# A decoder layer with every engine's instruction order laid out anew

## The chip, the cores and the metric

One core of one Trainium2 chip runs the whole layer. The metric is device time in microseconds. Five engines work side by side, each through its own list in program order: TensorE (PE), VectorE (DVE), ScalarE (ACT), GpSimd (POOL), and SyncE (SP), which only issues transfers here. An instruction that waits for a semaphore holds back all that stands behind it on its engine.

## The reference, cut to what matters

```python
x = x + gelu(layernorm(x) @ ((w1.T @ w2.T) * sparse_mask) + b2)     # "attn": erf gelu
x = x + matmul(fake_quant(layernorm(x)), fake_quant(ctx))           # "xattn"
x = x + layernorm(x) @ weight.T + bias (+ a LoRA term)              # "ffn"
# x: 2 x 512 x 1024 f32; ctx: 2 x 1024 x 1024; w1, w2, mask, weight: 1024 x 1024
# fake_quant(v): q = clip(round(v / s + z), 0, 255); (q - z) * s
```

The mask is a band: the matrix product w1.T @ w2.T is kept within 72 columns of each diagonal block. For the start indices that are given no batch uses LoRA.

## The kernel before, in words

The rows of x are eight tiles of 128 rows (numbers 0 to 7, `ntiles`), and every product runs in single precision split in two: an operand is stored as a high part (`..._hi`, rounded by ScalarE) and a low part (`..._lo`, the rest, by VectorE or GpSimd), and each product is three matmuls (hi·hi, hi·lo, lo·hi, the `PASSES`).

*Front.* Eight tiles of w2 (512 KB each) land in `raw`, are transposed by TensorE into a pair of PSUM banks (L616, eight transposes of 128 by 128), and leave as `wt_hi` (ScalarE, L947, two halves) and `wt_lo` (VectorE, L1209). Eight blocks of w1 land in the space of the later context codes, tile `q`; `w1_hi` (ScalarE, L966) and `w1_lo` (GpSimd, L1568) split each into one of three buffers, so a block's split waits until an earlier attention block has read its buffer (`W1_BUFFER`). TensorE's `attn_block(s)` (L634, 24 matmuls) forms the columns of block s inside its window of 272 (at the two ends 200); VectorE multiplies by the mask piece (`attn_mask`, L1277), ScalarE and GpSimd split the product again (`attn_hi`, `attn_lo`). `attn_block(s)` waits for the low halves of w2 tile s+1 and of w1 block s, and for the mask product of block s-2. VectorE's `constants()` (25 small steps, L1164 to L1195) makes the scales from six small loads that `spread_row` (a matmul) has spread over the partitions; `bias_rows()` follows.

*Tiles of x.* For each tile: statistics (L1234, L1237), a reciprocal root by GpSimd (L1555, L1557), normalise (L1241), transpose, split, `mix` (the masked product, L750 and L774), gelu (L980), add; statistics again, codes (`quantiser` on GpSimd, `quantiser_input` on ScalarE, `quantise` on VectorE), `transpose_q`, `xattn` (L800) against the context codes (`ctx_scale`, L955, then `round_codes`, L205), add; statistics, normalise, transpose, split, `ffn` in two halves (L869), add, store. Meanwhile the eight tiles of `weight` take w2's place in `wt_hi` and `wt_lo` (`weight_transposes`, `weight_hi`, `weight_lo`). The first steps are an order written out by hand for each engine (`first_steps`); from tile 3 on, `step(i, b)` is the same for each tile.

*Banks.* Transposed tiles go to bank pair `tb`, or to `fb` or `xb` where `FB_GROUPS` and `XB_GROUPS` say so. A transpose waits for the low halves of the tile that had the same pair before.

*End.* The kernel also proves that the mask has nothing outside its windows: ScalarE sums what lies outside (`mask_count`, L1042, eight times, over the mask loaded once more by `mask_whole`), VectorE adds up (L1262), TensorE brings the sum to one number (`outside_windows`, L642) between the two halves of the last ffn, VectorE writes a flag (L1268), and each engine branches on it; SyncE stores the last tile in two halves (L576). ScalarE also seeds each ffn's banks with the bias (`seed_fb`, L1023).

Of the kernel before, what the change touches and what calls it, by code (L numbers as in the profile page):

```python
# [50 lines left out]
def decoder_layer(nc, x, ctx_in, w1, w2, b2, mask, s1, z1, s2, z2, weight, bias, lora_a, lora_b, lora_start, out):  # L51
# [27 lines left out]
    with ExitStack() as ctx:  # L79
# [291 lines left out]
        FB_GROUPS = [("w2", 0), ("w2", 2), ("w2", 5), ("ln1", 0), ("w", 2), ("ln1", 1), ("w", 5), ("w", 6)]  # L371
        XB_GROUPS = [("w", 0), ("w", 4)]
# [41 lines left out]
        def _(sp):  # L414
            def program(general):
# [44 lines left out]

                w2_tile(0)
                w1_block(0)
                w2_tile(1)
                w2_tile(2)
                w1_block(1)
                w2_tile(3)
                x_load(0)
                w1_block(2)
                mask_block(0)
                w1_block(3)  # L470
                w2_tile(4)
                w2_tile(5)
                mask_block(1)
                w1_block(4)
                ctx_tile(0)
                mask_block(2)
                w1_block(5)
                w2_tile(6)
                w2_tile(7)
                ctx_tile(1)  # L480
                mask_block(3)
                w1_block(6)
                mask_block(4)
                w1_block(7)
                mask_block(5)
                ctx_tile(2)
                ctx_tile(3)
                x_load(1)
                mask_block(6)
                weight_tile(0)  # L490
                mask_block(7)
                ctx_tile(4)
                weight_tile(1)
                weight_tile(2)
# [28 lines left out]
                def first_steps():  # L523
                    stage_dense(0)
                    weight_tile(3)
                    x2_load()
                    ctx_tile(5)
                    weight_tile(4)
                    ctx_tile(6)
                    weight_tile(5)  # L530
                    stage_dense(1)
                    weight_tile(6)
                    ctx_tile(7)
# [3 lines left out]
                    weight_tile(7)  # L537
                    stage_dense(2)
# [4 lines left out]
                    b2_load()  # L543
# [25 lines left out]
                def step(i, b):  # L569
                    if below(i, ntiles):  # L570
                        stage_dense(i)
                    if isinstance(i, int) and i == STEPS - 1:
                        for h in range(2):
                            cols = slice(h * half, (h + 1) * half)
                            sp.wait_ge(out_done, 2 * i + h - 1)
                            sp.dma_start(of[i - 2][:, cols], xt[:, (i - 2) % XR, cols]).then_inc(stored, 16)  # L576
# [15 lines left out]
            with sp.If(special > 0):  # L592
                sp.wait_ge(stored, 16 * (STEPS - 1))
# [8 lines left out]
            with sp.Else():  # L602
                sp.wait_ge(stored, 16 * (STEPS - 1))
# [3 lines left out]
        def _(pe):  # L607
            def program(general):
# [61 lines left out]
                w2_transposes(1)  # L670
                w2_transposes(2)
                spread_row()
# [5 lines left out]
                w2_transposes(5)  # L678
                attn_block(3)
                w2_transposes(6)  # L680
# [197 lines left out]
                def first_steps():  # L878
# [6 lines left out]
                    load_registers()  # L885
# [4 lines left out]
                    ln1_transposes(2)  # L890
                    xattn(0, 0)
# [41 lines left out]
        def _(act):  # L933
            def program(general):
# [94 lines left out]
                def w2_hi(n):  # L1029
                    hi_parts(wt_hi(n), g_w2(n))  # L1030
# [14 lines left out]
                def first_steps():  # L1045
                    w1_hi(0)
                    w2_hi(0)
                    w2_hi(1)
                    w1_hi(1)
# [5 lines left out]
                    w2_hi(4)  # L1055
                    attn_hi(1)
                    w1_hi(4)
                    w2_hi(5)
                    attn_hi(2)
                    ctx_scale(0)  # L1060
                    w1_hi(5)
                    w2_hi(6)
                    attn_hi(3)
                    w1_hi(6)
# [3 lines left out]
                    ctx_scale(2)  # L1068
                    ctx_scale(3)
                    attn_hi(4)  # L1070
                    attn_hi(5)
                    ln1_hi(0)
                    ctx_scale(4)
                    attn_hi(6)
                    weight_hi(0)
# [6 lines left out]
                    ln1_hi(1)  # L1082
                    weight_hi(3)
                    weight_hi(4)
                    weight_hi(5)
                    ctx_scale(6)
                    quantiser_input(0)
                    ctx_scale(7)
# [5 lines left out]
                    weight_hi(6)  # L1094
                    weight_hi(7)
                    quantiser_input(1)
                    ctx_scale(9)
                    gelu_half(2, 0)
                    q1t_copy(1)
                    gelu_half(2, 1)  # L1100
                    ln3_hi(0)
                    seed_fb(0, 0)
                    ctx_scale(10)
                    seed_fb(0, 1)
                    quantiser_input(2)
                    ctx_scale(11)
                    ctx_scale(12)
                    q1t_copy(2)
                    seed_fb(1, 0)
# [551 lines left out]
```

## Time and profile before

| | us |
|---|---|
| median of 3 runs | 224.32 (224.13 to 224.8) |
| profiled execution | 223.84 |
| its span, first to last instruction | 222.0 |
| busy in the span: TensorE / VectorE / ScalarE / GpSimd | 206.7 / 146.7 / 112.8 / 65.5 |

The span is the stretch that the profile covers; 1.84 us lie around it. Busy shares are means over stages with different limits, so the timelines and the chain of waits are read by stage. A timeline row gives the start, the time, the engine, the line, the operation, its output and inputs, and in brackets the idle time before it with what ended it. Ends of matmuls are modelled.

### The profile page before, as it was taken

To read this page: it belongs to the slowest core of one execution; us is meant where nothing else is said; L and a number is where in the kernel's file an instruction comes from. 1 tells how busy PE (TensorE), PEld (TensorE's weight loads), DVE (VectorE), ACT (ScalarE), POOL (GpSimd) and SP (SyncE) were. 2 spreads that over 40 slices of the span, in tenths; PEclk is the share of its full clock that TensorE was granted. 3 is DMA by queue.
4 is the path that set the end of the run, shared out by engine and by line. 5 is a ranking of instruction groups with operands and counts; after the bars stand their busy time and mean duration, and the time that the engine had idled before them with its cause. 6 is when DMAs were issued, how large, how long until landed. Compare 5 with 4: busy or idle time off the path is not lost.

```text
span 222.0 us, 3683 instructions
## 1 busy us (share of the span) xinstructions
PE 206.7 (93%) x1276; PEld 170.8 (77%) x1276; DVE 146.7 (66%) x258; ACT 112.8 (51%) x184; POOL 65.5 (29%) x114
## 2 busy tenths in 40 slices
PE   2799778999999999999999999999999999999991
PEld 2699778999868688788688869877886887688770
DVE  0489996899999987877677737756773762552011
ACT  2673637979978666434542454143333404561800
POOL 6477665859365332013002201300130020010000
PEclk9999999999999999999999999999999999999998
DMA  6999999569930552540040022003101640274211
GB/s 219 387 378 375 396 386 392 214 228 419 356 136 3 178 200 94 205 177 0 33 159 0 0 94 96 0 0 125 63 0 52 231 192 1 94 224 156 94 53 53
DMA packets 18002, 35.90 MB, mean 162 GB/s; under 512 B 1212, under 2 KB 10428, under 8 KB 17982
## 3 DMA queue, kind: packets, MB, share of 16 engines
q1 hardware_dynamic: 17968, 35.65, 44.0%
q8 instruction: 10, 0.16, 0.3%
q14 instruction: 10, 0.08, 0.1%
q10 hardware_dynamic: 14, 0.00, 0.0%
HBM read 31.45 MB, written 4.19 MB: 161 GB/s over the span
## 4 chain that ended last, share of the span: by engine, by line
PE 68%; DVE 17%; DMA 3%; issue 3%; ACT 3%; POOL 2%; SPq 1%; DVEq 0%; POOLq 0%; ACTq 0%
PE fb L869 37%; PE xb L800 11%; PE yb L774 8%; PE tb L616 6%; DVE wt_lo L1209 5%; PE yb L634 4%; DMA q<-in_L_attn_w 3%; DVE bn L1234 2%; ACT attn_f L1042 2%; DVE ln L1241 1%; POOL q L205 1%; PE xb L788 1%; DVE brow L1201 1%; DVE q L205 1%; DVE lsel L1189 1%
## 5 line engine op out<-in xcount | busy, mean ns | idle before, releaser
L869 PE MATMUL fb<-wt_hi,lnw 128*128 128x512 f32 x256 | 83.9, 397 | 0.0
L869 PEld LDWEIGHTS fb<-wt_hi,lnw 128*128 128x128 f32 x256 | 48.1, 188 | 9.9
L869 PE MATMUL fb<-wt_lo,lnw 128*128 128x512 f32 x128 | 49.9, 390 | 0.0
L1555 POOL TENSOR_TENSOR veps<-mv,powc 128x1 f32<-128x1 f32 x24 | 4.9, 203 | 106.2 <-DVE mv L1237 105.9
L1234 DVE BATCH_NORM_STATS2 bn<-xt 128x6 f32<-128x512 f32 (+1 forms) x48 | 30.8, 683 | 2.0 <-issue 0.7
L774 PE MATMUL yb<-attn_hi,lnw 128*128 128x200 f32 (+2 forms) x160 | 30.5, 284 | 0.0
L800 PE MATMUL xb<-q,q1t 128*128 128x512 bf16 x128 | 30.0, 379 | 0.2 <-ACT q1t L1006 0.2
L869 PEld LDWEIGHTS fb<-wt_lo,lnw 128*128 128x128 f32 x128 | 24.1, 188 | 4.5
L774 PEld LDWEIGHTS yb<-attn_hi,lnw 128*128 128x128 f32 x160 | 25.5, 190 | 0.6
L1209 DVE TENSOR_TENSOR lnw<-tb,lnw 128x512 fp32r<-128x512 f32 x28 | 18.0, 686 | 11.7 <-ACT lnw L947 11.7
L947 ACT ACTIVATE lnw<-tb 128x512 fp32r<-128x512 f32 x28 | 15.2, 595 | 19.9 <-PE tb L616 19.9
L1434 DVE TENSOR_TENSOR xt<-fb,xt 128x512 f32<-128x512 f32 (+1 forms) x16 | 11.0, 685 | 20.1 <-PE fb L869 20.1
L634 PE MATMUL yb<-wt_hi,lnw 128*128 128x272 f32 (+1 forms) x112 | 21.7, 289 | 2.1 <-DVE wt_lo L1209 1.1
L1000 ACT ACTIVATE fbuf<-xt,qs 128x1024 uint8<-128x1024 f32 (+1 forms) x8 | 10.0, 1244 | 25.2 <-POOL qs L1587 25.2
L800 PEld LDWEIGHTS xb<-q,q1t 128*128 128x128 bf16 x128 | 12.0, 98 | 13.7 <-ACT q1t L1006 1.8
L774 PE MATMUL yb<-attn_lo,lnw 128*128 128x200 f32 (+2 forms) x80 | 22.4, 280 | 0.0
L1241 DVE TENSOR_SCALAR ln<-xt,mv,rstd 128x1024 f32<-128x1024 f32 (+1 forms) x16 | 13.7, 859 | 10.1 <-POOL rstd L1557 10.1
L634 PEld LDWEIGHTS yb<-wt_hi,lnw 128*128 128x128 f32 x112 | 17.8, 189 | 2.6 <-issue 2.6
L1568 POOL TENSOR_TENSOR lnw<-q,lnw 128x1024 fp32r<-128x1024 f32 x7 | 16.9, 2407 | 8.9 <-ACT lnw L966 8.9
L980 ACT ACTIVATE fbuf<-yb 128x512 f32<-128x512 f32 x16 | 9.5, 596 | 17.1 <-PE yb L774 17.1
L634 PE MATMUL yb<-wt_lo,lnw 128*128 128x272 f32 (+1 forms) x56 | 15.9, 284 | 0.0
L774 PEld LDWEIGHTS yb<-attn_lo,lnw 128*128 128x128 f32 x80 | 15.2, 190 | 0.4
(108 smaller groups left out, 315.6 us busy)
## 6 DMA issues: line engine op xcount, KB each, us to landing
craw<-in_ctx SPq DMA_DIRECT2D x10, 512.0 KB, 4.5
raw<-in_L_attn_w SPq DMA_DIRECT2D x8, 512.0 KB, 6.9
q<-in_L_attn_w SPq DMA_DIRECT2D x8, 512.0 KB, 7.4
xt<-in_x SPq DMA_DIRECT2D x8, 512.0 KB, 4.6
raw<-in_L_ffn_weight SPq DMA_DIRECT2D x8, 512.0 KB, 7.5
out<-xt SPq DMA_DIRECT2D x7, 512.0 KB, 2.6
q<-in_ctx SPq DMA_DIRECT2D x6, 512.0 KB, 5.9
raw<-in_L_attn_sparse_mask SPq DMA_DIRECT2D x4, 512.0 KB, 4.2
```

The lines of the kernel that those rows point to most:

```text
L616: last = pe.transpose(banks(g)[h][:, k * P:(k + 1) * P], src[:, (h * kh + k) * P:(h * kh + k + 1) * P], ident[:, :])
L634: last = pe.matmul(yb[p][:, 0:w], hi_lo[a][:, k, :], wt[b][:, k, w0:w0 + w], start=(k == 0 and n == 0), stop=(k == ktiles - 1 and n == 2))
L774: last = pe.matmul(yb[h][:, a - h * half:b - h * half], ln1t[:, l, s, :], attn[r][:, s, a - w0:b - w0], start=False, stop=(final and m == ...
L800: return pe.matmul(xb[h][:, :], q1t[:, k, :], q2[:, b * ktiles + k, h * half:(h + 1) * half], start=(k == 0), stop=(k == ktiles - 1), skip ...
L869: last = pe.matmul(fb[h][:, :], ln3_buffer(i)[:, l, k, :], wt[r][:, k, cols], start=False, stop=(k == ktiles - 1 and m == 2), skip_group_c ...
L947: act.activation(dst(h), banks(g)[h][:, :].rearrange("p (k c) -> p k c", c=P), ACT.Copy).then_inc(hi_done, 1)
L1000: act.activation(q8, xt[:, i % XR, :], ACT.Identity, bias=qs[:, 2:3], scale=qs[:, 0:1]).then_inc(v_done, 1)
L1209: dve.tensor_tensor(dst(h), banks(g)[h][:, :].rearrange("p (k c) -> p k c", c=P), src_hi(h).bitcast(F32), ALU.subtract).then_inc(lo_done, 1)
L1234: dve.bn_stats(bn[:, n, 6 * h:6 * h + 6], xt[:, i % XR, h * half:(h + 1) * half]).then_inc(bn_done[n], 1)
L1241: return dve.tensor_scalar(dst, xt[:, i % XR, :], mv[:, n, 0:1], rstd[:, n:n + 1], ALU.subtract, ALU.mult)
L1434: dve.tensor_tensor(xt[:, t % XR, cols], fb[h][:, :], xt[:, t % XR, cols], ALU.add).then_inc(out_done, 1)
L1568: pool.tensor_tensor(w1_split(s)[1], w1_all[:, s, :, :], w1_split(s)[0].bitcast(F32), ALU.subtract).then_inc(w1lo_done, 1)
```

## The change

No computation changes; the order does, and with it some bank pairs and two places at the end. Core of the diff (old lines with -, new with +; for SyncE and VectorE the new order stands whole up to the point where it joins the old one):

```diff
-        FB_GROUPS = [("w2", 0), ("w2", 2), ("w2", 5), ("ln1", 0), ("w", 2), ("ln1", 1), ("w", 5), ("w", 6)]
-        XB_GROUPS = [("w", 0), ("w", 4)]
+        FB_GROUPS = [("w2", 0), ("w2", 2), ("w2", 4), ("w2", 5), ("w", 2), ("w", 5), ("w", 6)]
+        XB_GROUPS = [("w", 1), ("ln1", 1), ("w", 4)]
 # SyncE: the last store is a function; its second half stands in both arms of the branch
+            def last_store(h):
+                cols = slice(h * half, (h + 1) * half)
+                sp.wait_ge(out_done, 2 * ntiles + 1 + h)
+                sp.dma_start(of[ntiles - 1][:, cols], xt[:, (ntiles - 1) % XR, cols]).then_inc(stored, 16)
...
             sp.wait_ge(flags_ready, 1)
             special = sp.value_load(flags[0:1, 0:1], min_val=0, max_val=1)
             with sp.If(special > 0):
+                last_store(1)
...
             with sp.Else():
+                last_store(1)
                 sp.wait_ge(stored, 16 * (STEPS - 1))
 # SyncE: the loads, new order
+  w1_block(0) w2_tile(0) w2_tile(1) w1_block(1) w2_tile(2) w2_tile(3) ctx_tile(0) w2_tile(4) w1_block(2) w2_tile(5)
+  mask_block(0) w1_block(3) mask_block(1) w2_tile(6) w1_block(4) mask_block(2) x_load(0) w1_block(5) mask_block(3)
+  w1_block(6) w2_tile(7) mask_block(4) mask_block(5) ctx_tile(1) ctx_tile(2) w1_block(7) x_load(1) mask_block(6)
+  ctx_tile(3) mask_block(7) ctx_tile(4) weight_tile(0..2) weight_tile(3) ctx_tile(5) x2_load ctx_tile(6)
+  weight_tile(4) weight_tile(5) ctx_tile(7) weight_tile(6) weight_tile(7) b2_load bias_load load_x(3) ctx_tile(8) ...
 # SyncE before: w2 0, w1 0, w2 1, w2 2, w1 1, w2 3, x 0, w1 2, mask 0, w1 3, w2 4, w2 5, mask 1, w1 4, ctx 0, ...
 # TensorE
                 w2_transposes(1)
+                spread_row()
                 w2_transposes(2)
-                spread_row()
...
                 w2_transposes(5)
+                w2_transposes(6)
                 attn_block(3)
-                w2_transposes(6)
...
                     ffn(0, 0, range(4, 8))
+                    ln1_transposes(3)
+                    ffn(0, 1, range(6))
                     transpose_q(2)
-                    ffn(0, 1, range(6))
                     ffn(0, 1, range(6, 8))
-                    ln1_transposes(3)
 # ScalarE, step(i, b): counts ahead of the second seed
                         ln3_hi(i - 1)
-                        for h in range(2):
-                            seed_fb(i - 1, h)
-                    if isinstance(i, int) and ntiles - 1 <= i <= ntiles and not general:
-                        for s in range(4 * (i - ntiles + 1), 4 * (i - ntiles + 1) + 4):
-                            mask_count(s)
+                        seed_fb(i - 1, 0)
+                        if isinstance(i, int) and ntiles - 1 <= i <= ntiles and not general:
+                            for s in range(4 * (i - ntiles + 1), 4 * (i - ntiles + 1) + 4):
+                                mask_count(s)
+                        seed_fb(i - 1, 1)
 # ScalarE, front, new order
+  w1_hi(0) w2_hi(0) w1_hi(1) w2_hi(1) w2_hi(2) w2_hi(3) w1_hi(2) attn_hi(0) w1_hi(3) w2_hi(4) w1_hi(4) ctx_scale(0)
+  w2_hi(5) attn_hi(1) attn_hi(2) w1_hi(5) w2_hi(6) w1_hi(6) attn_hi(3) w2_hi(7) ctx_scale(1) w1_hi(7) ctx_scale(2)
+  attn_hi(4) ctx_scale(3) ln1_hi(0) ctx_scale(4) attn_hi(5) weight_hi(0) attn_hi(6) weight_hi(1) attn_hi(7) weight_hi(2)
 # VectorE, front, new order
+  row_ints w2_lo(0) w2_lo(1) w2_lo(2) constants w2_lo(3) attn_mask(0) bias_rows w2_lo(4) attn_mask(1) ln1_stats(0)
+  attn_mask(2) w2_lo(5) attn_mask(3) w2_lo(6) ln1_normalised(0) attn_mask(4) w2_lo(7) round_codes(0) ln1_stats(1)
+  attn_mask(5) round_codes(1) ln_lo(ln1 0) ln1_normalised(1) attn_mask(6) round_codes(3) attn_mask(7)
 # VectorE before: w2_lo(0) w2_lo(1) row_ints w2_lo(2) ln1_stats(0) w2_lo(3) attn_mask(0) constants attn_mask(1)
 #   w2_lo(4) attn_mask(2) bias_rows w2_lo(5) round_codes(0) ln1_normalised(0) w2_lo(6) attn_mask(3) ...
 # GpSimd, front, new order
+  w1_lo(0) w1_lo(1) w1_lo(2) attn_lo(0) w1_lo(3) w1_lo(4) attn_lo(1) rsqrt_of(0, 0) attn_lo(2) w1_lo(5) w1_lo(6)
+  attn_lo(3) w1_lo(7) rsqrt_of(0, 1) attn_lo(4..7) round_codes(2) ...
```

VectorE's and ScalarE's steps for tiles 0 to 2 of x change places too: on VectorE, tile 2's `quantise` now stands behind `x2_stats(1)`, `output(0, 0)` and `round_codes(11)`, and `ln1_normalised(3)` ahead of `x1_stats(2)`; on ScalarE `seed_yb(3, ...)` stands ahead of `seed_fb(0, 1)` and `ln1_hi(3)`.

## Rows read from the trace of the kernel before

**Rows 1.** The page, busy tenths of TensorE in 40 slices of 5.55 us

```profile
PE   2799778999999999999999999999999999999991
```

**Rows 2.** Timeline of TensorE, 0 to 45 us (start us, us, operation [idle before, releaser])

```profile
4.37 1.94 PE L616 MATMUL fb<-ident,raw 128*128 128x128 f32 x8 [4.37 <-POOL ln L1530]
...
11.87 1.28 PE L616 MATMUL tb<-ident,raw 128*128 128x128 f32 x8
...
24.73 0.36 PE L634 MATMUL yb<-wt_hi,lnw 128*128 128x272 f32 x1 [1.13 <-DVE wt_lo L1209]
...
29.86 0.37 PE L634 MATMUL yb<-wt_hi,lnw 128*128 128x272 f32 x1 [1.01 <-issue]
...
34.06 1.16 PE L616 MATMUL tb<-ident,raw 128*128 128x128 f32 x8 [0.95 <-DVE wt_lo L1209]
...
35.00 0.37 PE L634 MATMUL yb<-wt_hi,lnw 128*128 128x272 f32 x1
...
44.75 1.04 PE L616 MATMUL xb<-ident,raw 128*128 128x128 f32 x8
```

**Rows 3.** Timeline of TensorE, 47 to 73 us

```profile
47.29 0.47 PE L750 MATMUL yb<-brow,pick 128*128 128x512 f32 x1
...
72.75 2.54 PE L800 MATMUL xb<-q,q1t 128*128 128x512 bf16 x11
```

**Rows 4.** Timeline of VectorE, 10 to 29 us

```profile
10.98 0.15 DVE L1158 CAST row<-row_i 1x4 f32<-1x4 int32 x1
...
13.29 1.28 DVE L1234 BATCH_NORM_STATS2 bn<-xt 128x6 f32<-128x512 f32 x2
...
16.23 0.15 DVE L1164 COPY ld<-xb 128x4 f32<-128x4 f32 x1
...
20.32 2.18 DVE L1189 TENSOR_SCALAR lsel<-lsel 128x2 f32<-128x2 f32 x1
...
22.95 0.14 DVE L1195 TENSOR_TENSOR flags<-nnz 1x1 int32<-1x1 f32 x1
...
25.11 2.62 DVE L1201 CAST brow<-ln 2x512 fp32r<-2x512 f32 x1
...
28.47 1.29 DVE L1209 TENSOR_TENSOR wt_lo<-fb,wt_hi 128x512 fp32r<-128x512 f32 x2
```

**Rows 5.** Timeline of GpSimd, 20 to 36 us

```profile
20.08 2.39 POOL L1568 TENSOR_TENSOR lnw<-q,lnw 128x1024 fp32r<-128x1024 f32 x1 [1.36 <-ACT lnw L966]
...
31.54 1.23 POOL L1563 TENSOR_TENSOR attn_lo<-attn_f,attn_hi 128x272 fp32r<-128x272 f32 x1
...
35.40 0.78 POOL L1563 TENSOR_TENSOR attn_lo<-attn_f,attn_hi 128x272 fp32r<-128x272 f32 x1 [2.63 <-ACT attn_hi L974]
```

**Rows 6.** Timeline of ScalarE, 5 to 28 us

```profile
5.76 1.06 ACT L966 ACTIVATE lnw<-q 128x1024 fp32r<-128x1024 f32 x1 [1.54 <-DMA q<-in_L_attn_w]
...
26.03 1.24 ACT L955 ACTIVATE craw<-craw,ld,cst 128x1024 uint8<-128x1024 f32 x1
```

**Rows 7.** Busy time by stretch: engines, granted clock, share and GB/s of the loads

```profile
33.00:38.00 5.00, 4.05 (x33) 3.86 (x33) 3.07 (x7) 3.11 (x5) 2.43 (x2) 1.00 1.03 388
```

**Rows 8.** Tile q, which holds w1's blocks, 0 to 75 us: time to landing

```profile
DMA to landing us min/median/max: 4.3/6.8/9.3
```

**Rows 9.** Timelines of ScalarE, VectorE and TensorE from 205 us; SP's own waits

```profile
205.92 0.60 ACT L1023 ACTIVATE fb<-raw 128x512 f32<-128x512 f32 x1 [5.04 <-DVE xt L1434]
...
211.06 0.17 DVE L1262 TENSOR_REDUCE nnz_d<-nnz 128x1 f32<-128x20 f32 x1 [5.18 <-ACT attn_f L1042]
...
211.38 0.19 PE L642 MATMUL xb<-ones,nnz_d 128*1 128x1 f32 x2 [0.79 <-DVE nnz_d L1262]
...
SPq L602 <- DMA out<-xt: 1.9, 1, 1.9
```

**Rows 10.** Chain of waits, from 199 us (start us, us, what)

```profile
199.70 5.47 PE fb L869 x24
...
211.57 5.72 PE fb L869 x24
```

More of the change, by code:

```diff
@@ L523, in first_steps @@
                 def first_steps():
+                    weight_tile(0)
+                    weight_tile(1)
+                    weight_tile(2)
                     stage_dense(0)
                     weight_tile(3)
+                    ctx_tile(5)
                     x2_load()
-                    ctx_tile(5)
+                    ctx_tile(6)
                     weight_tile(4)
-                    ctx_tile(6)
                     weight_tile(5)
                     stage_dense(1)
+                    ctx_tile(7)
                     weight_tile(6)
-                    ctx_tile(7)
+                    weight_tile(7)
+                    stage_dense(2)
+                    b2_load()
                     bias_load()
@@ L572, in step @@
                     if isinstance(i, int) and i == STEPS - 1:
-                        for h in range(2):
-                            cols = slice(h * half, (h + 1) * half)
-                            sp.wait_ge(out_done, 2 * i + h - 1)
-                            sp.dma_start(of[i - 2][:, cols], xt[:, (i - 2) % XR, cols]).then_inc(stored, 16)
+                        last_store(0)
                         if general:
+                            last_store(1)
                             sp.wait_ge(stored, 16 * (STEPS - 1))
@@ L602, in _ @@
             with sp.Else():
+                last_store(1)
                 sp.wait_ge(stored, 16 * (STEPS - 1))
@@ L1325, in program @@
                         dve.nop()
+                w2_lo(4)
+                attn_mask(1)
+                ln1_stats(0)
+                attn_mask(2)
+                w2_lo(5)
+                attn_mask(3)
+                w2_lo(6)
+                ln1_normalised(0)
+                attn_mask(4)
+                w2_lo(7)
+                round_codes(dve, 0)
+                ln1_stats(1)
                 attn_mask(5)
-                ln1_stats(1)
+                round_codes(dve, 1)
+                ln_lo(ln1t, g_ln1(0))
+                ln1_normalised(1)
+                attn_mask(6)
                 round_codes(dve, 3)
-                ln_lo(ln1t, g_ln1(0))
-                attn_mask(6)
                 attn_mask(7)
@@ L1467, in first_steps @@
                     round_codes(dve, 8)
+                    round_codes(dve, 9)
                     ln_lo(ln3t, g_ln3(0))
+                    ln1_stats(3)
+                    x2_half(1, 0)
+                    x2_half(1, 1)
                     adapters(0)
-                    round_codes(dve, 9)
+                    round_codes(dve, 10)
+                    ln1_normalised(3)
                     x1_stats(2)
-                    ln1_stats(3)
-                    round_codes(dve, 10)
-                    x2_half(1, 0)
-                    quantise(2)
-                    x2_half(1, 1)
-                    round_codes(dve, 11)
                     x2_stats(1)
                     output(0, 0)
-                    ln1_normalised(3)
+                    round_codes(dve, 11)
+                    quantise(2)
+                    ln_lo(ln1t, g_ln1(3))
+                    ln3_tile(1)
                     round_codes(dve, 12)
-                    ln3_tile(1)
                     output(0, 1)
-                    ln_lo(ln1t, g_ln1(3))
                     round_codes(dve, 13)
@@ L1596, in first_steps @@
                     w1_lo(3)
+                    w1_lo(4)
                     attn_lo(1)
-                    w1_lo(4)
+                    rsqrt_of(0, 0)
+                    attn_lo(2)
                     w1_lo(5)
-                    attn_lo(2)
+                    w1_lo(6)
                     attn_lo(3)
-                    w1_lo(6)
                     w1_lo(7)
+                    rsqrt_of(0, 1)
                     attn_lo(4)
                     attn_lo(5)
-                    rsqrt_of(0, 1)
                     attn_lo(6)
```

95 lines of the change are left out of this document (37 added, 58 removed).

## The prediction

> **What bounds the kernel now.** I read the page's slices first. TensorE's line [rows 1] is at 9 tenths from the eighth slice (38.9 us) to the last but one; before that it reads 2, 7, 9, 9, 7, 7, 8. So whatever a new order can win lies in the first 39 us or in the last slices. Between them TensorE is the bound, and a start earlier by some time is an end earlier by the same time, if nobody else falls behind.
>
> TensorE's timeline of the front [rows 2] says what the holes are. The first weight tile is transposed at 4.37 us and takes 1.94 us; one of eight transposes takes 0.85 us later on (three tiles between 44.75 and 47.29 us [rows 2, 3]). The fourth tile comes at 11.87 us, the first attention block at about 12.9. Then three holes: 1.13 us before block 3 (24.73), 1.01 before block 4 (29.86), 0.95 before tile 7 (34.06). From 35.00 to 44.75 us two blocks, a transpose and a last block follow with no hole.
>
> VectorE's timeline [rows 4] says where the three holes come from. A step with one tensor takes some 0.15 us when small, but L1189 took 2.18 us, L1201 2.62. GpSimd's timeline [rows 5] has an operation of 2.4 us over the first of them: it began at 20.08, and L1189, begun at 20.32, ended at 22.50, as GpSimd did. The low halves of w2 (L1209, 1.29 us a tile [rows 4]) queue behind them, and TensorE waits for these.
>
> **The Trainium skill on this.** The page "SBUF — State Buffer", section "Who interferes with whom", gives these two engines one shared pair of ports, which the instruction that starts first holds for its whole length. The trace agrees (20.08 to 22.50 us, above). The rule cuts both ways, which speaks against the change: it is a rival below.
>
> **The change, part by part.** I lay the new order out by hand, with durations of this trace: a hi step of ScalarE 1.06 us, a scaling 1.24 [rows 6], a lo tile of VectorE 1.29, statistics 1.5 with their last step, a mask product 0.4 [rows 4], a w1 low half of GpSimd 2.4, an attention low half 0.8 [rows 5], a block 3.0 (the first and last 2.8), a tile 0.85 to 0.9.
>
> *Loads.* The queue is full to 38 us (388 GB/s [rows 7]), 1.35 us for 512 KB and 0.36 us for a mask piece. The same six tiles stand first in both orders, so the sixth lands at 11.8 as before, and the n-th, with m masks ahead, at 11.8 + 1.35(n-6) + 0.36m. That gives w1 block 2 (n=9) 15.9, w1 block 4 (n=13, m=2) 22.0, x tile 0 (n=14, m=3) 23.7, weight tile 2 (n=26, m=8) 41.7.
>
> *The first 20 us.* w1 block 0 goes first, so w2 tile 0 is the second to land: 5.8 (the second landed at 5.76 [rows 6]). TensorE starts 1.4 us later, but this is not lost: tile 3 cannot come before 11.8 in either order. It ends at 12.7, block 0 runs 12.7 to 15.5, block 1 to 18.5 (block 0 began at 12.9 before). The spread row, now ahead of tile 2, hangs on six small loads; the trace shows no landing of them, only that the step that needs them ran at 10.98 [rows 4]. If they land by 7.8 it costs nothing, which I take, since they are issued by 2.7 us; at 11 it costs 1.1. A second unknown is whether tiles 2 and 3 run at the slow rate of the start: 0 to +1.3 us; I take 0, since before the change tile 3 was fast after two tiles in a row, and here tiles 0 and 1 run in a row from 5.8 to 9.7.
>
> constants() took from 16.23 to 23.09 us [rows 4]; less 2.0 at L1189 and 1.7 of the same kind ahead of it, it is 3.1 us. It now starts at 13.1, behind lo 2, while GpSimd has nothing (w1 low half 1 ends at 12.5, number 2 waits for w1 block 2, 15.9 + 1.06). So it ends at 16.2, lo 3 at 17.5. Block 2 waits for w1 low half 2: 17.0 + 2.4 = 19.5.
>
> *The three holes.* bias_rows() falls at 17.8 beside that low half and so isn't kept clear of it; it ends at 21.0, lo 4 at 22.3, just ahead of TensorE (block 2 ends at 22.5). Tiles 5 and 6 follow, block 3 at 24.25. On VectorE the statistics of x tile 0 wait for 23.7, end at 25.2, mask 2 at 25.6, lo 5 at 26.9 (its hi step at 23.1 + 1.24 + 1.06 = 25.4). w1 low half 4 ends at 25.6. So block 4 starts when block 3 ends, 27.25 (29.86 before). Then w1 hi 5, which needs block 3's buffer, 27.3 to 28.4, its low half to 30.9; tile 7 runs 30.25 to 31.1, and block 5 starts at 31.1 (35.00 before). From here the 9.75 us of the same work follow (35.00 to 44.75): w1 low halves 6 and 7 are ready at 33.9 and 37.8, ahead of 35.0 and 38.0. Block 7 ends at 40.85: 3.9 us earlier.
>
> *From 41 to 90 us.* Weight tile 2 (landing 41.7) is wanted at 42.6; mix 0 starts at 43.5 (47.29 before [rows 3]). ln1 tile 1 now shares bank pair xb with weight tile 4, which therefore waits for the low halves of ln1: gelu ends at 48.15, hi at 49.2, lo half at 49.65, where TensorE is free at 49.2; 0.45 us is lost. mix 1 starts at 51.5. The statistics of x1 end at 51.7, and by the same steps as before the codes are there 4.15 us later, 55.85: TensorE, free at 55.5, waits 0.35 us. The first xattn is at 57.75, mix 2 at 63.0, the second xattn, which waits 0.35 us for ln3, at 69.2: 3.55 us ahead of the 72.75 [rows 3]. In what follows, to mix 3, each wait is met with over 1 us to spare (the tightest: codes 2 at 81.6, wanted at 83.1), though ten steps change places. I carry 3.6 us.
>
> *The tail.* ffn 7's first half ends at 210.59; the one-column product of L642 waits 0.79 us for the mask sums (211.06), which wait for counts that ScalarE begins only after the last seed [rows 9]. That seed stood idle 5.04 us. In the new order four counts (4.5 us, from that seed's end at 206.5 to 211.0) lie in this idle time: 200.9 to 205.4, and the seed still starts at 205.9. The sums come at 206.1 and L642 at once. The four counts before the seed of ffn 6 end 2 us ahead of its use. The chain of waits [rows 10] gives the last half 5.72 us and the half that ends at 205.17 5.47, so 0.25 comes on top of 0.72 (0.79 less what the product itself takes): 0.95 us together.
>
> *SyncE's branch.* Before the change SP, having issued the last store, still waited 1.9 us for it to land (L602 [rows 9]); the branch was hidden by that. Moved ahead, it lies under ffn 7's second half, since the flag is there as that half begins. Worth 0; bounds: 0 as hidden, 0.3 if part of the 1.9 is not the store.
>
> **The sum.** 3.6 + 0.95 + 0 = 4.55 us. The profiled execution took 223.84 us with a span of 222.0, so 219.3 on its own scale. It lies 0.48 under the median of 224.32, which gives 219.8; I say 219.7.
>
> **Rivals.**
>
> *A. The lock turns round.* GpSimd's low halves become what TensorE waits for (block 5 has 0.2 us to spare), and a one-tensor step that begins first holds GpSimd. For it: an attention low half took 1.23 us at 31.54 beside VectorE's steps and 0.78 at 35.40 [rows 5], 0.45 us more; and my layout still has one-tensor steps beside long ones (17.8, 30.2, 33.5, 36.3), so the change only partly does what it says. Two to four such meetings on the chain through w1's buffers: 0.9 to 1.8 us, 220.6 to 221.5. By the same rule of the Trainium skill ("SBUF — State Buffer", "Who interferes with whom") each meeting costs the one that came second the rest of the other's instruction.
>
> *B. The loads decide.* Every landing is an estimate, and weight tile 2 (0.9 us to spare) and w1 block 2 (none) are tight. Loads late by 1.5 us: TensorE gets about 2 us in front, 221.3.
>
> *C. Slower: VectorE held by x tile 0.* It was the seventh tile to be asked for and is now the fourteenth; the masks and lo 5 are queued behind its statistics, and block 4 waits for these. Free to a landing of about 24.0, each us beyond costs one; at 28.6 the gain is gone, and the kernel is slower past it. Against it: asked for near 16.4 us, with the longest time to landing among the tiles of w1's buffer, 9.3 us [rows 8], it lands at 25.7, cost 1.7. At 30.5 it would be 226.2.
>
> *D. Only the tail.* The front comes out as before, as VectorE's sum of work was the bound there after all: 223.4. Against it: VectorE has idle time in my layout at 22.6 and at 27.
>
> **How the numbers follow.** Forecast, 218.4 to 220.5: 0.62. A and B, 220.5 to 222.5: 0.20. D, near 223.4: 0.05. C or another order that stalls, over 225: 0.07. Better than 218.4 (small waits that my layout counts and the chip does not): 0.06. The range takes the forecast's case with A and B and the better end: 218.2 to 222.4, which leaves out about 0.17. What a measurement can tell from no change is 0.3%, 0.7 us: faster 0.87, same 0.05, slower 0.08.
>
> **What would show it.** Block 0 near 12.7, block 4 near 27.3, block 7's end near 41, the first xattn near 57.8, mix 3 near 89.3; L1189 at 0.2 us; no hole over 0.6 us after 13 us; L642 directly behind ffn 7's first half; SP's last wait about as long as now. Wrong: holes of 1 us before blocks 2 to 5 (A if w1's low halves end late, B if w1's loads do, C if VectorE waits for x); a first block past 13.5 (small loads or slow transposes); a hole after 70 us, which would mean the new order of VectorE there is late.

## The result and the profile after

The change took 1.5 us off, a third of the forecast, and the time lies outside the range: 222.81 us median of 9 runs (221.91 to 223.77) against 224.33 for the kernel before beside them, ratio 0.994 with an interval of 0.9923 to 0.9957. The profiled execution, the fastest of the nine, took 221.91 us with a span of 220.1. Executions over 1.5% above the fastest of their kernel count as slow and are left out of the medians and ratios below. Line numbers of the new kernel are about 5 higher (L616 is L621, L800 is L805).

The page's slices of TensorE, after, answer to [rows 1]; the 7, 7 and 8 of before are gone:

```profile
PE   0899999999999999999999999999999999999991
```

TensorE's timeline, after (columns as in [rows 2]); with it [rows 2, 3] are to be compared:

```profile
6.31 1.94 PE L621 MATMUL fb<-ident,raw 128*128 128x128 f32 x8 [6.31 <-DMA raw<-in_L_attn_w]
...
10.94 1.97 PE L621 MATMUL fb<-ident,raw 128*128 128x128 f32 x8 [0.25 <-DMA raw<-in_L_attn_w]
12.70 1.91 PE L621 MATMUL tb<-ident,raw 128*128 128x128 f32 x8
14.27 0.52 PE L639 MATMUL yb<-wt_hi,lnw 128*128 128x200 f32 x1
...
43.05 1.03 PE L621 MATMUL tb<-ident,raw 128*128 128x128 f32 x8
...
69.31 0.61 PE L793 MATMUL xb<-ident_b,qb 128*128 128x128 bf16 x8
70.63 1.16 PE L621 MATMUL tb<-ident,ln 128*128 128x128 f32 x8 [0.28 <-DVE wt_lo L1214]
71.63 2.54 PE L805 MATMUL xb<-q,q1t 128*128 128x512 bf16 x11
```

The three holes of [rows 2] are gone: from block 0 at 14.27 us to the first weight tile at 43.05 nothing stands idle. But the tiles 2 and 3 run at 1.9 us each, block 0 is 1.4 us later than before, and the weight tile is 1.70 us earlier (44.75 before), not 3.9. At the second xattn 1.12 us are left (72.75 before).

The tail, after, answers to [rows 9, 10]: VectorE's and TensorE's timelines, SP's own waits, and two pieces of the chain of waits:

```profile
204.78 0.17 DVE L1267 TENSOR_REDUCE nnz_d<-nnz 128x1 f32<-128x20 f32 x1
...
209.50 0.19 PE L647 MATMUL xb<-ones,nnz_d 128*1 128x1 f32 x2
...
SPq L606 <- DMA out<-xt: 2.7, 1, 2.7
...
209.57 0.12 PE xb L647 x2
209.69 5.70 PE fb L874 x24
```

The mask sums stand ready 4.55 us before they are used, and the one-column product follows the first half at once. From the second xattn to the end of the span are 148.47 us, 149.25 before: 0.78 us on these profiles.

### The profile page after: what moved, and what is told of

The parts are those of the page before. It is cut to its first block, busy times and chain, and to the rows that moved or that the text cites. A ratio compares the mean times of both kernels' runs of the same rounds, so it can differ in the third digit from the quotient of the medians.

```text
span 220.1 us, 3682 instructions
## 1 busy us (share of the span) xinstructions
PE 207.7 (94%) x1276; PEld 171.9 (78%) x1276; DVE 143.0 (65%) x258; ACT 112.8 (51%) x184; POOL 64.8 (29%) x114
## 4 chain that ended last, share of the span: by engine, by line
PE 82%; POOL 5%; DMA 4%; DVE 3%; ACT 2%; issue 2%; SPq 1%; POOLq 0%; DVEq 0%; ACTq 0%
PE fb L874 40%; PE xb L805 13%; PE yb L639 10%; PE yb L779 8%; PE tb L621 7%; DMA raw<-in_L_attn_w 4%; POOL q L205 3%; PE fb L621 2%; PE xb L793 2%; ACT fbuf L1005 1%; POOL rstd L1562 1%; DVE qb L1390 1%; POOL attn_lo L1568 1%; DVE lnw L1214 0%; ACT q1t L1011 0%
## 5 line engine op out<-in xcount | busy, mean ns | idle before, releaser
L805 PE MATMUL xb<-q,q1t 128*128 128x512 bf16 x128 | 30.0, 380 | 0.2 <-ACT q1t L1011 0.2
L952 ACT ACTIVATE lnw<-tb 128x512 fp32r<-128x512 f32 x30 | 16.3, 595 | 21.1 <-PE tb L621 20.9
L1214 DVE TENSOR_TENSOR lnw<-tb,lnw 128x512 fp32r<-128x512 f32 x30 | 19.3, 684 | 12.0 <-ACT lnw L952 12.0
L805 PEld LDWEIGHTS xb<-q,q1t 128*128 128x128 bf16 x128 | 12.0, 98 | 14.0 <-ACT q1t L1011 2.1
L1005 ACT ACTIVATE fbuf<-xt,qs 128x1024 uint8<-128x1024 f32 (+1 forms) x8 | 9.9, 1240 | 24.4 <-POOL qs L1592 24.4
L639 PE MATMUL yb<-wt_hi,lnw 128*128 128x272 f32 (+1 forms) x112 | 22.2, 294 | 0.0
L1246 DVE TENSOR_SCALAR ln<-xt,mv,rstd 128x1024 f32<-128x1024 f32 (+1 forms) x16 | 13.5, 842 | 10.1 <-POOL rstd L1562 10.1
L639 PEld LDWEIGHTS yb<-wt_hi,lnw 128*128 128x128 f32 x112 | 18.4, 195 | 0.1
L621 PEld LDWEIGHTS tb<-ident,ln 128*128 128x128 f32 x120 | 13.8, 140 | 3.0 <-DVE ln L1246 1.0
```

Source lines behind the costliest of these rows:

```text
L621: last = pe.transpose(banks(g)[h][:, k * P:(k + 1) * P], src[:, (h * kh + k) * P:(h * kh + k + 1) * P], ident[:, :])
L639: last = pe.matmul(yb[p][:, 0:w], hi_lo[a][:, k, :], wt[b][:, k, w0:w0 + w], start=(k == 0 and n == 0), stop=(k == ktiles - 1 and n == 2))
L805: return pe.matmul(xb[h][:, :], q1t[:, k, :], q2[:, b * ktiles + k, h * half:(h + 1) * half], start=(k == 0), stop=(k == ktiles - 1), skip ...
L952: act.activation(dst(h), banks(g)[h][:, :].rearrange("p (k c) -> p k c", c=P), ACT.Copy).then_inc(hi_done, 1)
L1005: act.activation(q8, xt[:, i % XR, :], ACT.Identity, bias=qs[:, 2:3], scale=qs[:, 0:1]).then_inc(v_done, 1)
L1214: dve.tensor_tensor(dst(h), banks(g)[h][:, :].rearrange("p (k c) -> p k c", c=P), src_hi(h).bitcast(F32), ALU.subtract).then_inc(lo_done, 1)
```

## The experiments

Times are medians; "before" is the kernel before in the same set of runs, 224.44 to 224.56 us.

**1. The tail alone.** The kernel before with the one edit on ScalarE that is quoted in front (counts ahead of the second seed).

> The kernel before with one edit: ScalarE's four mask counts stand ahead of the second seed (tiles 6 and 7), as in the changed kernel; SyncE's branch stays. Both theories below agree here: the tail is worth 0.9 us (last half of the ffn directly behind the first), so 223.4 us against 224.3. If it is worth nothing, the 0.9 us in the tail of the changed kernel came from SyncE's branch.

Measured 223.63 (before 224.49), ratio 0.9967, interval 0.9952 to 0.9982. That is 0.86 us for the tail (0.4 to 1.1 by the interval); so the front, with all its new orders, is worth about 0.66 of the 1.52 us.

**2. The slow start.** Tiles 2 and 3 at the slow rate were the first thing that the trace showed to differ from the forecast. Dummy transposes in front of the first tiles keep TensorE occupied:

```diff
+                def warm(n):
+                    for _ in range(n):
+                        pe.transpose(xb[1][:, 0:P], ident[:, :], ident[:, :])
+                warm(20)            # lead: only this; through: also 7 behind tile 0 and 12 behind spread_row()
                 w2_transposes(0)
```

The same in the kernel before has 11 and 18 of them.

> The changed kernel with 20 extra transposes of the identity (into a bank that nothing reads yet) on TensorE ahead of the first weight tile, from 1.9 us on. Theory W (the gain was lost because TensorE's transposes and the first block ran at the slow rate until 15.9 us, so block 0 began at 14.3 instead of 12.7): tiles 2 and 3 take 0.9 us each instead of 1.9 and 1.7, block 0 begins near 12.9, no hole over 1 us follows, time 221.0 or a bit less (1.4 to 2 us under the changed kernel's 222.8). Rival L (loads and the splits of w1 and w2 decide; TensorE's rate at the start is covered): block 0 near 12.9 too, but holes before blocks 2 to 5 take it back, time 222.5 to 223. If the rate falls again in the wait for tiles 1 and 2, block 0 stays near 14 and the time does too.

> The changed kernel with 20 extra transposes ahead of the first weight tile, 7 between the first and the second, 12 behind the spread row, so that TensorE has work all the time to tile 2. W: as with the lead alone, or better if the rate would fall in the waits between the tiles: block 0 near 12.9, time near 221.0. L: 222.5 to 223, with holes before blocks 2 to 5.

> The kernel before with 11 extra transposes ahead of the first weight tile and 18 between the first and the second. W: there the slow rate cost nothing, as tile 3 lands at 11.8 and was transposed at the fast rate already, so no change: 224.3, block 0 at 12.7 to 12.9. If it gets 1 us faster or more, the rate of the start was a loss in both kernels and doesn't explain the difference between them.

Measured 223.04, 223.16 and 224.62: the kernel after doesn't gain, nor does the one before. In the second of them each of the first four tiles takes 1.09 or 1.10 us, block 0 comes at 13.14, and yet the second xattn comes at 73.19. So in these kernels the rate of the start is not what decides the time; something behind it does.

**3. The same kernel again**, and with the first six loads in the order of before (`w2 0, w1 0, w2 1, w2 2, w1 1, w2 3`, ScalarE's steps to match).

> The changed kernel itself once more, as a measure for the three beside it: 222.8 us, block 0 of the attention at 14 to 14.5 us.

> The changed kernel with the first six loads in the order of before (w2 tile 0 ahead of w1 block 0, w1 block 1 behind w2 tile 2) and ScalarE's first splits to match; no extra work on TensorE. W (slow rate at the start): tile 0 at 4.3 us again, the fast rate by tile 3, block 0 at 12.9 instead of 14.3. What follows in time: W alone says 221 or less; with the loads as the next bound (B: x tile 1 lands near 35 to 38 us, three us later than the layout has it, and weight tile 2 at 42 to 44.5) little of the 1.4 us reaches the end: 222 to 223, with waits of VectorE for x tiles 1 and 2.

Measured 222.71 and 223.05. The profile of the unchanged kernel was the most useful of all, since that execution had the fast rate from tile 2 on. TensorE's timeline of it:

```profile
10.50 1.09 PE L621 MATMUL fb<-ident,raw 128*128 128x128 f32 x8 [0.20 <-DMA raw<-in_L_attn_w]
...
12.57 0.34 PE L639 MATMUL yb<-wt_hi,lnw 128*128 128x200 f32 x1
...
23.84 1.16 PE L621 MATMUL fb<-ident,raw 128*128 128x128 f32 x8 [1.25 <-DVE wt_lo L1214]
...
42.31 1.04 PE L621 MATMUL tb<-ident,raw 128*128 128x128 f32 x8
...
70.15 0.61 PE L793 MATMUL xb<-ident_b,qb 128*128 128x128 bf16 x8 [1.12 <-DVE qb L1390]
71.47 1.16 PE L621 MATMUL tb<-ident,ln 128*128 128x128 f32 x8 [0.29 <-DVE wt_lo L1214]
72.47 1.89 PE L805 MATMUL xb<-q,q1t 128*128 128x512 bf16 x8
```

Block 0 starts at 12.57, as forecast, and the weight tile is 2.4 us ahead of before, but at the second xattn, 72.47, nearly all is gone. Two new losses show. The first is the hole of 1.25 us before tile 5. VectorE's and GpSimd's timelines there:

```profile
17.76 1.66 DVE L1205 CAST pick<-ln 128x256 fp32r<-128x256 f32 x1
...
20.20 2.77 DVE L1208 TENSOR_TENSOR brow<-ln,brow 2x512 fp32r<-2x512 f32 x1
...
23.00 1.29 DVE L1214 TENSOR_TENSOR wt_lo<-fb,wt_hi 128x512 fp32r<-128x512 f32 x2
...
19.93 2.50 POOL L1573 TENSOR_TENSOR lnw<-q,lnw 128x1024 fp32r<-128x1024 f32 x1
```

The subtraction of `bias_rows()`, which reads two tensors from SBUF, began 0.27 us after GpSimd's low half and ended 0.54 us after it: 2.77 us. The profile of the first execution of the same kernel, with the slow start, has the same two engines so:

```profile
20.66 0.68 DVE L1208 TENSOR_TENSOR brow<-ln,brow 2x512 fp32r<-2x512 f32 x1
...
22.21 4.76 POOL L1573 TENSOR_TENSOR lnw<-q,lnw 128x1024 fp32r<-128x1024 f32 x2 [1.86 <-ACT lnw L971]
```

GpSimd was idle there, the subtraction took 0.68 us, and no hole followed. In the profiles of e_old_start and e_light, with a fast start, it took 2.78 and 2.77, with holes of 1.23 and 1.22. The low halves of w2 tile 4 stand behind it. This is the place that rival A named (17.8 us), but the other way round: there VectorE's step was to hold GpSimd, and TensorE to wait for GpSimd's low halves; here GpSimd's low half holds VectorE's step, and TensorE waits for VectorE's low halves. The Trainium skill, "SBUF — State Buffer", section "Who interferes with whom", says that a VectorE instruction with two SBUF inputs contends with a GpSimd one that reads SBUF; the trace agrees, 0.68 us against 2.77.

The second loss is the hole of 1.12 us before the second tile of codes. The chain of waits of the same execution leads back from it to a load:

```profile
53.58 0.33 SPq L523
...
53.95 0.43 SPq L519
...
54.50 0.36 SPq L572
...
54.90 9.82 DMA craw<-in_ctx
...
66.96 1.13 ACT craw L960
68.09 1.14 ACT fbuf L1005
...
69.25 0.75 DVE qb L1390
```

SP issues the load of b2 (L523), the bias, x tile 3, and only then context tile 8, which lands 9.8 us later. ScalarE waits 3.64 us for it (its timeline):

```profile
64.75 1.24 ACT L960 ACTIVATE craw<-craw,ld,cst 128x1024 uint8<-128x1024 f32 x1 [3.64 <-DMA craw<-in_ctx]
```

Behind it in ScalarE's list stand weight_hi(6), the scaling of context tile 9, and the input of the second quantiser.

**4. Lighter or earlier loads.** Context tiles 2 to 4 with only their first 128 columns loaded (this leaves out part of the computation), and x tile 1 put ahead of w1 block 7 and context tiles 1 and 2, with ScalarE and VectorE to match. Both have the start of e_old_start.

```diff
 # e_light                                              # e_loads, SyncE
+  some = slice(0, P) if c in (2, 3, 4) else slice(0, d)
+  sp.dma_start(ctx_at(c)[:, some], cf[c][:, some])...  +  mask 5, x 1, w1 7, ctx 1, mask 6, ctx 2, mask 7, ctx 3, ctx 4
```

> The same, but of context tiles 2, 3 and 4 only the first 128 of 1024 columns are loaded (the rest of these tiles is whatever lies there), so 1.4 MB, 3.6 us of the queue, are left out ahead of the ffn's weights. B (the loads take the gain back): x tiles 1 and 2 and the weight tiles land early enough, holes before mix 1 shrink, time 1 to 2 us under the run with the old start. If the loads are not it (VectorE's and GpSimd's own chain from block 7 to the codes of tile 0 is): within 0.4 us of it.

> The old start, all loads whole, but in another order: x tile 1 ahead of w1 block 7 and of context tiles 1 and 2, context tile 3 behind the last mask piece; on ScalarE w1 block 7 and the high half of ln1 tile 0 no longer behind scalings that wait for context tiles; on VectorE mask product 7 (for which x tile 2's load waits) ahead of the codes of context tile 3. B: mask products 5 to 7 and so x tile 2's load come 1 to 2 us earlier, time 0.5 to 1.5 us under the old start alone. If the loads are not it: no change, or slower by the context codes being late for the first xattn.

Measured 222.51 and 221.98 (before 224.56), 0.54 and 1.07 us less than e_old_start, whose start both have. The ratios are 0.9911 (0.9879 to 0.9943) and 0.9886 (0.9861 to 0.9911), against 0.9933 (0.9908 to 0.9959). So fewer loads in the front are not told apart from no change, but the second order gains. What in it gains is not shown: in its profile (222.37) the weight tile comes at 42.01 after a slow start, and 2.97 us of holes follow before the second xattn.

**5. The two suspects, one at a time.**

```diff
 # e_bias, VectorE                    # e_b2, SyncE
   row_ints()                             weight_tile(7)
   w2_lo(0)                           -   b2_load()
+  bias_rows()                            bias_load()
   w2_lo(1)                               load_x(3)
   ...                                    ctx_tile(8)
   attn_mask(0)                           ctx_tile(9)
-  bias_rows()                        +   b2_load()
```

> The kernel after, with VectorE's three steps of bias_rows() moved from behind the first mask product to behind the low halves of w2 tile 0, where GpSimd has little to do. Theory P (a two-input step of bias_rows held by GpSimd is what makes the hole of 1.25 us before tile 5): the subtraction takes about 0.7 us in place of 2.77, the hole before tile 5 is under 0.4 us, block 7's end and the first weight tile come 0.8 to 1.2 us earlier where the start was at the fast rate, and less than that where it was slow; in the time 0.3 to 0.8 us, 222.0 to 222.5, as later waits take some back. Rival L (the loads of x tiles and context tiles set the end of the front): the hole goes, but the second xattn stays at 72.5 and the time at 222.8.

> The kernel after, with SyncE's load of b2 moved from ahead of the bias, x tile 3 and context tile 8 to behind context tile 9. Theory L (ScalarE's wait for context tile 8, behind which the input of the second quantiser stands, makes the wait before the second tile of codes): context tile 8 lands 1 to 2 us earlier (near 63), ScalarE waits under 2 us for it, the hole before the second tile of codes is under 0.6 us, and the time is 0.3 to 0.8 us less, 222.0 to 222.5. Rival (the second tile of codes is late by VectorE's and GpSimd's own order): ScalarE's wait shrinks, the hole doesn't, 222.8.

> e_b2 once more, unchanged. If the 1.3 us that it gained over the kernel after are b2's place: 221.3 to 221.9. If they were chance among executions: 222.5 to 223.0.

Moving b2 gives 221.55, and 221.24 in a second set (ratios 0.9859, 0.9836 to 0.9881, and 0.9855, 0.9827 to 0.9883): 1.3 and 1.6 us less than the kernel after. In the profile of the second, SP's issues, then ScalarE and TensorE:

```profile
52.34 0.33 SPq L519 DMA_DIRECT2D raw<-in_L_ffn_bias  x1
52.79 0.36 SPq L572 DMA_DIRECT2D xt<-in_x  x1
53.19 1.72 SPq L450 DMA_DIRECT2D craw<-in_ctx  x2
54.95 0.59 SPq L523 DMA_DIRECT2D raw<-in_L_attn_b  x1
...
60.62 1.26 ACT L960 ACTIVATE craw<-craw,ld,cst 128x1024 uint8<-128x1024 f32 x1
...
13.82 0.52 PE L639 MATMUL yb<-wt_hi,lnw 128*128 128x200 f32 x1
...
42.28 1.04 PE L621 MATMUL tb<-ident,raw 128*128 128x128 f32 x8
...
68.53 0.62 PE L793 MATMUL xb<-ident_b,qb 128*128 128x128 bf16 x8
...
70.76 3.62 PE L805 MATMUL xb<-q,q1t 128*128 128x512 bf16 x16
```

Context tile 8 is there when ScalarE comes to it, no hole before the codes, and from the weight tile to the second xattn it takes 28.48 us; the forecast said 28.35 (69.2 less 40.85). In the kernel after, SP's own wait for b2's buffer and its issues were:

```profile
SPq L523 <- PE fb L621: 2.2, 1, 2.2
...
54.14 0.33 SPq L523 DMA_DIRECT2D raw<-in_L_attn_b  x1
54.51 0.43 SPq L519 DMA_DIRECT2D raw<-in_L_ffn_bias  x1
55.06 0.36 SPq L572 DMA_DIRECT2D xt<-in_x  x1
55.46 1.62 SPq L450 DMA_DIRECT2D craw<-in_ctx  x2
```

b2's load waits for weight tile 5, the bias for tile 4; so the first of them in the list holds the rest. Then most profiles fall into one line (start of ScalarE's scaling of context tile 8, its wait for the load, start of the second tile of codes on TensorE, all from the timelines):

| profile of | first weight tile | ctx 8 | wait | codes 2 | codes 2 less ctx 8 |
|---|---|---|---|---|---|
| after | 43.05 | 63.91 | 2.42 | 69.31 | 5.40 |
| e_after_again | 42.31 | 64.75 | 3.64 | 70.15 | 5.40 |
| e_old_start | 42.30 | 64.03 | 3.27 | 69.44 | 5.41 |
| e_loads | 42.01 | 64.41 | 3.11 | 69.81 | 5.40 |
| e_warm_through | 42.55 | 65.48 | 2.86 | 70.88 | 5.40 |
| e_bias | 43.25 | 65.23 | 3.54 | 70.63 | 5.40 |
| e_b2 | 44.17 | 63.28 | 0.64 | 70.41 | 7.13 |
| e_b2_again | 42.28 | 60.62 | 0 | 68.53 | 7.91 |

In the new orders with b2 ahead, the second tile of codes starts 5.40 us after ScalarE comes to context tile 8 (in e_warm_lead and e_light too), and in each of them ScalarE has waited 2.42 to 3.74 us for its landing; so the landing sets the codes. The constant distance alone would not show this: it is 7.91 in e_b2_again and 7.90 in the kernel before, where ScalarE doesn't wait for this load.

In the first profile of the kernel after, no hole shows because the front was just as late: from the first weight tile to the second tile of codes are 26.26 us, as in e_b2_again (26.25), against 27.84 in e_after_again. In that execution the load cost next to nothing, and it was the fastest of nine. An earlier front is lost at this load, which is most of why experiments 2 and 3 moved nothing. Part of it is lost sooner: before weight tile 4, which shares a bank pair with x tile 1, stand 0.36 us in the first profile of the kernel after, 0.71 in e_after_again and 1.74 in e_warm_through, and b2's load waits for tile 5 behind it.

e_bias gave 222.65. Its profile had a slow start, where no hole stands before tile 5 in any profile here, so it doesn't tell of the hole. A fast start doesn't always bring the hole either: in e_warm_through and e_warm_lead GpSimd's low half began only as the subtraction ended or later (21.38 and 21.95 us, against 21.42); the subtraction took 0.68 us, and no hole follows.

**6. The same edit in the kernel before.** b2's load ahead of the bias, nothing else.

> The kernel before with one edit: SyncE's load of b2 stands ahead of the bias, where the change put it. Theory L (that place of b2, ahead of x tile 3 and context tile 8, is by itself what costs): context tile 8 lands later than in before, ScalarE waits for it, and the kernel takes 0.5 to 1.3 us more, 225.0 to 225.8. Rival (it costs only together with the change's ScalarE order, in which the scaling of context tile 9 stands ahead of the second quantiser's input; before it stands behind): ScalarE waits, but TensorE does not, 224.3 to 224.7.

Measured 226.37, ratio 1.0081 (1.0048 to 1.0113): 1.9 us slower. Its profile, TensorE and ScalarE:

```profile
68.43 1.29 PE L616 MATMUL tb<-ident,raw 128*128 128x128 f32 x8 [2.04 <-DMA raw<-in_L_ffn_weight]
74.91 0.62 PE L788 MATMUL xb<-ident_b,qb 128*128 128x128 bf16 x8
...
67.19 1.24 ACT L955 ACTIVATE craw<-craw,ld,cst 128x1024 uint8<-128x1024 f32 x1 [3.88 <-DMA craw<-in_ctx]
```

Here weight tile 7 is queued behind context tile 8 as well, and TensorE waits for that too. So the place alone costs, with ScalarE's old order as with the new, and more than expected; but the 1.9 us hold both waits, and are not the price of context tile 8 alone.

**7. The edits together.** e_loads with both moves of 5; that with the transposes of x tile 1 put back in bank pair `fb`; that with GpSimd's `round_codes` of context tile 5 given to VectorE; and the start of e_old_start with `bias_rows()` moved, without and with b2 moved (the last one profiled twice).

```diff
 # e_best_fb
-        FB_GROUPS = [..., ("w2", 5), ("w", 2), ("w", 5), ("w", 6)]
-        XB_GROUPS = [("w", 1), ("ln1", 1), ("w", 4)]
+        FB_GROUPS = [..., ("w2", 5), ("w", 2), ("ln1", 1), ("w", 5), ("w", 6)]
+        XB_GROUPS = [("w", 1), ("w", 4)]
 # e_best_rc, besides
-        POOL_ROUNDS = (2, 5)
+        POOL_ROUNDS = (2,)
```

> The loads and orders of e_loads, with both moves of bias_rows and b2. If the three causes are separate: 0.4 to 1.0 us under e_loads, 221.0 to 221.6. If they share one later wait: 221.9 as e_loads.

> e_best, with the transposes of x tile 1 put back into the bank pair fb that they had in the kernel before. Theory (sharing xb with weight tile 4 makes the hole of 0.4 to 1.2 us there, which the prediction put at 0.45): no hole before weight tile 4, at most 0.5 us before weight tile 5, and 0.2 to 0.6 us less than e_best. Rival (the codes of x tile 0 set the end of this stretch in any case): the hole moves to the first tile of codes, same time as e_best.

> e_best_fb with GpSimd's second round_codes (context tile 5, 2.85 us, beside which the first quantiser waited 0.6 us) given to VectorE, between tiles 4 and 6. Theory (the codes of x tile 0 set the end of this stretch, and GpSimd's long step is what they wait for): the hole before the first tile of codes falls from 1.34 us to about 0.7, and the time by 0.3 to 0.6 us, 220.9 to 221.1. Rival: VectorE's added 0.7 us comes out at the context codes or the second tile of codes, no change, 221.4.

> The kernel after with the first six loads in the order of before (the start of e_old_start, which had the fast rate by the fourth tile and a hole of 1.23 us before tile 5), and bias_rows() moved to behind the low halves of w2 tile 0. Theory P: the low halves of w2 tile 4 stand ready by 22.2 us, no hole over 0.3 us before tile 5, the first weight tile at 41.2 to 41.6 us (42.30 in e_old_start) if the start is as fast. The time moves less, 222.4 to 223.0, as the late context tile 8 takes most of it back. Rival: the step that begins first behind bias_rows() is held in its place, the hole stays at about 1.2 us and the weight tile at 42.3.

> The kernel after with three edits: the first six loads in the order of before, bias_rows() behind the low halves of w2 tile 0, b2's load behind context tile 9. If the missing time is the sum of b2's place and, in executions with a fast start, of the step of bias_rows beside GpSimd: profiled with a fast start (tile 3 at 1.1 to 1.3 us) no hole before tile 5, the first weight tile at 41.2 to 41.6, the second xattn at 69.7 to 70.2, 220.0 to 220.6 us; with a slow start the weight tile at 42.3 and 221.0 to 221.6. The median between these, 220.4 to 221.4. Rival: another step of VectorE is held there in its place, the hole of about 1.2 us stays with a fast start, 221.3 to 222.

> The same kernel once more, for a second profile of it, as the start differs from execution to execution: with a fast start no hole over 0.3 us between block 0 and the first weight tile, by theory P; a hole of 1.2 us before tile 5 by its rival; with a slow start neither.

Measured 221.70, 221.40, 223.84, 221.40 (three executions), 221.43, and 222.93 in one further execution. None beats b2's move alone by more than the runs differ (221.55 and 221.24). The gains don't add up either. e_sum differs from e_old_bias in b2's place alone, and the medians are the same (221.43 and 221.40; the interval of the latter reaches from 220.2 to 222.2); e_best, with both moves, is 0.28 us under e_loads. e_old_bias came out under its forecast with b2 still ahead, and its only profile is of an execution of 224.25 us, so why is not shown. The 1.3 to 1.6 us are thus b2's price in the kernel after; in these two other orders it doesn't show on medians.

e_best reaches the weight tile at 41.59 with no hole behind block 0, 0.7 us ahead of e_b2_again, and loses it at 51.28:

```profile
51.28 1.17 PE L621 MATMUL xb<-ident,raw 128*128 128x128 f32 x8 [1.18 <-DVE lnw L1214]
```

This is the bank pair shared by x tile 1 and weight tile 4. With the pair parted (e_best_fb) this hole goes, and one of 1.34 us comes at 57.9 before the first tile of codes: the rival of that run was right, the codes of x tile 0 set the end of this stretch. Giving VectorE the rounding (e_best_rc) shortens that hole to 0.85 us and opens one of 1.25 before the second codes, 2.4 us slower in all. In the profiles the second xattn shows 0.95 of it (71.99 against 71.04), and 1.1 lies behind TensorE's last matmul (5.9 us to the end of the span against 4.8); what delayed the end there is not shown.

All four profiles with `bias_rows()` moved and the loads of the kernel after or of e_old_start started slowly (tile 3 at 1.91 to 1.94 us), so whether the move alone removes the hole of a fast start stays open. For it: e_best, with tile 3 at 1.16 us, has no hole, but it has other loads too.

## Why the prediction was wrong, step by step

- **Right: the three holes of [rows 2]** are gone, and L1189 (now L1194) takes 0.17 us. This fits VectorE's waits behind GpSimd as their cause; as so many orders changed at once, it is not shown apart from the rest. **Right: the tail**, 0.95 forecast, 0.86 measured alone; SyncE's branch is worth nothing (from TensorE's end to the span's end 4.7 us in both profiles; SP's own last wait is 2.7 us where it was 1.9, as SP comes to it earlier and the store no sooner).
- **Failed: the way from the first xattn to the second ("mix 2 at 63.0, the second xattn, which waits 0.35 us for ln3, at 69.2").** It counts no wait for a load. I followed the waits of the five engines, but not SP's list behind weight tile 7. There the change puts b2 ahead of the bias, x tile 3 and context tile 8, and ScalarE waited 2.42 to 3.74 us for context tile 8 with the second quantiser's input behind it. Moving b2 back alone took 1.3 to 1.6 us off. That "each wait is met with over 1 us to spare" was said of what follows 69.2, and there it held: no hole from the second xattn on, and 148.47 us to the end of the span. Rival B had the kind (a load decides) but named weight tile 2 and w1 block 2, the loads of the first 42 us.
- **Mis-sized: the first 41 us.** The weight tile was forecast at 40.85. With b2 moved alone it comes at 42.28 in the fastest of six executions (e_b2_again) and at 44.17 in the slowest of six (e_b2), 1.43 and 3.32 us later. Of its terms, "0 to +1.3 us; I take 0" for the slow rate should have been taken near its upper end. In e_b2_again block 0 is at 13.82 and not 12.7 (1.12 us), and it runs on at the slow rate for a while (0.31 us more from there to the weight tile than the 28.15 us forecast). The prediction's own sign of this, a first block past 13.5, came in the kernel after (14.27). In three profiles with a fast start (e_after_again, e_old_start, e_light) bias_rows() beside GpSimd takes its place. The sum held one such meeting, from 17.8 to 21.0 us; in e_after_again a second low half of GpSimd met the subtraction as well, the three steps ended at 22.97, and 1.25 us are lost before tile 5.
- **The bank pair of weight tile 4**: 0.45 us forecast, 0.36 to 1.74 seen. The wait was foreseen; its size was right in the first profile of the kernel after (0.36) and too small in others (1.18 in e_loads and e_best, 1.74 in e_warm_through).
- **Not seen:** rival C. x tile 0 was there at 24.0 in the profile after, inside its free bound; in e_loads, e_best and e_b2_again VectorE waited for it until 24.4 to 24.8, and no hole of TensorE followed. Rival D said that the front would come out as before; the weight tile came 1.70 and 2.44 us earlier in the two profiles of the kernel after, but only about 0.66 us reached the end on medians.
- In sum: with b2 moved, 2.94 and 3.20 us of the forecast 4.55 are there, so 1.35 to 1.61 are still missing. The 1.43 us at the weight tile in e_b2_again are of this size. No run has both a fast start throughout and b2's move alone, so it is read from one profile and not shown by experiment that the start is the rest.

## What to carry to other kernels

A front that is moved ahead meets the next thing that did not move. Follow the issuing queue's list as closely as the engines', past the stretch that is rearranged: a load that waits for a buffer holds every load behind it, and its price is read at the engine that waits for the last of these. When an edit that must matter doesn't move the time, look over several profiles for a constant distance (here 5.40 us) between a landing and what TensorE does next, and for an engine that waits for this landing in each: without the wait a distance can be constant too (7.91 us here). A stall that another order has cost (a two-tensor step of VectorE beside a long one of GpSimd) belongs in the sum once for each place where the new order leaves the two side by side.

## What was unexpected of the chip

The rate of TensorE's first transposes differs between executions of one kernel: tile 2 took 1.97 us in one profile of the kernel after and 1.09 in the other, and the slow rate lasted into block 0 (its first pairs of matmuls 0.63 us in the second profile of e_sum, 0.38 to 0.41 from 18 us on). In both profiles of the kernel after, TensorE stood idle up to its first matmul, at 6.31 and 6.13 us. The granted clock reads 1.00, the upper level, in both profiles for every stretch from 6 to 25 us, so the column doesn't show what differs. Context tile 8 took 8.4 us from issue to landing in one execution of the kernel after and 9.8 in another.
